# Seven chunks of a block multiplied by halves of TensorE's rows

**Trace summary.** The page is one execution under the profiler, slowest core; times in us unless marked ns, Lnnn a source line. Parts: engine busy times, 40 slices in busy tenths (PEclk is TensorE's granted clock), DMA queues, the critical chain, the costliest instruction groups (busy, mean ns, idle before and its releaser), DMA issues.

```text
span 689.6 us, 10127 instructions
## 1 busy us (share of the span) xinstructions
PE 682.4 (99%) x3102; PEld 560.9 (81%) x3102; DVE 555.1 (80%) x1057; ACT 391.1 (57%) x534; POOL 15.2 (2%) x35
## 2 busy tenths in 40 slices
PE   9999999999999999999999999999999999999997
PEld 5688888888888888888888888888888878888885
DVE  5786779669866976886697679679988999999996
ACT  4897443642553364245427433753887677777774
POOL 0100000000000000000000000000002000000000
PEclk9999999999999999999999999999999999999999
DMA  8996443453346244434524543585689989999951
GB/s 317 397 333 209 150 156 119 156 173 120 129 142 196 94 152 152 152 102 172 183 91 152 162 149 115 175 296 168 217 325 388 317 279 411 409 410 410 410 233 30
DMA packets 47543, 150.85 MB, mean 219 GB/s; under 512 B 5104, under 2 KB 9360, under 8 KB 47520
## 3 DMA queue, kind: packets, MB, share of 16 engines
q1 hardware_dynamic: 46144, 146.30, 59.7%
q0 software_dynamic: 1376, 4.29, 1.7%
HBM read 144.27 MB, written 6.29 MB: 218 GB/s over the span
## 4 chain that ended last, share of the span: by engine, by line
PE 93%; DMA 2%; DVE 2%; SPq 1%; ACT 1%; issue 1%; DVEq 0%; ACTq 0%
PE bank L913 28%; PE bank L915 28%; PE bank L914 28%; PE bank L969 2%; DMA adj_raw<-adj_t 2%; PE bank L956 2%; PE bank L955 2%; PE bank L958 2%; PE bank L983 1%; DVE adj_lo L621 1%; PE bank L976 1%; SPq L241 0%; PE bank L1066 0%; SPq L249 0%; DVE staged L723 0%
## 5 line engine op out<-in xcount | busy, mean ns | idle before, releaser
L621 DVE TENSOR_TENSOR adj_lo<-adj_raw,adj_hi 128x1024 fp32r<-128x1024 f32 x212 | 255.0, 1220 | 41.8 <-ACT adj_hi L404 38.3
L404 ACT ACTIVATE adj_hi<-adj_raw 128x1024 fp32r<-128x1024 f32 x172 | 181.2, 1063 | 148.9 <-PE bank L915 148.0
L913 PE MATMUL bank<-adj_hi,h_hi 128*128 128x512 f32 x504 | 199.7, 396 | 0.9 <-DVE adj_lo L621 0.6
L915 PE MATMUL bank<-adj_hi,h_lo 128*128 128x512 f32 x504 | 196.4, 390 | 0.0
L914 PE MATMUL bank<-adj_lo,h_hi 128*128 128x512 f32 x504 | 196.2, 389 | 0.0
L913 PEld LDWEIGHTS bank<-adj_hi,h_hi 128*128 128x128 f32 x504 | 94.7, 188 | 21.5 <-DVE adj_lo L621 1.2
L915 PEld LDWEIGHTS bank<-adj_hi,h_lo 128*128 128x128 f32 x504 | 94.6, 188 | 19.9
L914 PEld LDWEIGHTS bank<-adj_lo,h_hi 128*128 128x128 f32 x504 | 94.7, 188 | 18.5
L913 PE MATMUL bank<-adj_hi,x_hi 128*128 128x512 f32 x248 | 96.9, 391 | 0.1
L915 PE MATMUL bank<-adj_hi,x_lo 128*128 128x512 f32 x248 | 96.6, 389 | 0.0
L914 PE MATMUL bank<-adj_lo,x_hi 128*128 128x512 f32 x248 | 96.5, 389 | 0.0
(11 more groups left out here) (108 smaller groups left out, 570.7 us busy)
## 6 DMA issues: line engine op xcount, KB each, us to landing
adj_raw<-adj_t SPq DMA_DIRECT2D x216, 512.0 KB, 4.3
more_raw<-adj_t SPq DMA_DIRECT2D x40, 512.0 KB, 8.7
staged<-x SPq DMA_DIRECT2D x8, 256.0 KB, 11.5
x_kept<-x_new POOLq DMA_DIRECT2D x8, 256.0 KB, 2.8
node_b_kept<-node_b_new POOLq DMA_DIRECT2D x8, 256.0 KB, 3.2
x<-x_kept SPq DMA_DIRECT2D x8, 256.0 KB, 4.0
node_b<-node_b_kept SPq DMA_DIRECT2D x8, 256.0 KB, 4.7
y<-x SPq DMA_DIRECT2D x3, 512.0 KB, 9.4
```

The source lines that it names most:

```text
L404: nc.scalar.activation(adj_hi[:, c % RING, :], adj_raw[:, c % RAW_RING, :], ACT.Copy).then_inc(hi_ready, 1)
L621: nc.vector.tensor_tensor(adj_lo[:, c % RING, :], adj_raw[:, c % RAW_RING, :] if raw is None else raw, adj_hi[:, c % RING, :].bitcast(F32) ...
L913: nc.tensor.matmul(acc, hi, right_hi, start=start, stop=False)
L915: return nc.tensor.matmul(acc, lo, right_hi, start=False, stop=stop)
```

**Old kernel.**

| | before |
|---|---|
| median of 3 runs | 691.3 us |
| profiled execution, time | 691.22 us |
| profiled execution, span | 689.6 us |
| TensorE (PE) busy | 682.4 us, 99% |
| VectorE (DVE) busy | 555.1 us, 80% |
| ScalarE (ACT) busy | 391.1 us, 57% |
| DMA, mean over the span | 219 GB/s |
| granted TensorE clock | 0.998 of full |

**Reference program.**

```python
def _cxin_conv(x, a, eps, W, b):
    ax = a @ x
    h = ax + (1.0 + eps[0]) * ax
    for i in range(L):
        h = jax.nn.relu(h @ W[i].T + b[i])
    return h
...
h = jnp.maximum(_layernorm(x, axis=-1), 0.0)
x = x + (concat(_cxin_conv(h, adj), _cxin_conv(x2, adj)) @ Wm.T + bm)   # layer 0
h = jnp.maximum(_layernorm(x, axis=-1), 0.0)
node = h @ W1
hw = jnp.einsum('nc,kcf->nkf', h, W2)
z = adj @ jnp.einsum('nk,nkf->nf', node, hw)
x = x + jax.nn.relu(z + node @ b)                                       # layer 1
```

**Change tried.** Chunks 8 to 14 of the first block are multiplied by `both_by_halves`. Each product over 128 rows of the contraction becomes two over 64 rows, on the lower and the upper half of the rows, with h on one half and x2 on the other, and then swapped. The halves with `half == 0` add to banks 0 and 1, the others to banks 2 and 3. Behind chunk 14 ScalarE copies banks 2 and 3 to SBUF (`take_low`), and behind chunk 15 each copy is added to bank 0 or 1 by a product with the identity in float32 (`add_low`). A small product moves from bank 2 to bank 4.

```diff
--- before.py
+++ after.py
@@ -25,6 +25,8 @@
 FIRST_PASS = {"mlp": (1, 2, 3), "merge": 5, "residual": 5, "root": 6, "scale": 7, "normalize": 7, "turn": 8, "aux": 9, "pair": lambda n: 10 + n // 3}
 SECOND_PASS = {"mlp": (3, 5, 7), "merge": 8, "residual": 9, "root": 10, "scale": 10, "normalize": 12, "turn": 14, "aux": 16, "pair": lambda n: 17 + n * 4 // 3}
 OPEN = 3
+
+BY_HALVES = range(8, 15)
 
 PAIR_SPLIT_AT = (3, 5, 7, 9)
 
@@ -160,6 +162,7 @@
         x2_raw = staged
 
         late_psums = [staged[:, n, :].rearrange("p (k f) -> p k f", k=QK) for n in range(2)]
+        low_sums = [h2t_f32[:], node_b_new[:].rearrange("p t d -> p (t d)")]
         square_raw = act_f32[:].rearrange("p b n -> p (b n)")[:, 0:SQUARE]
 
         bank = [ctx.enter_context(nc.psum_tensor(f"bank{n}", [P, BLOCK], F32)) for n in range(8)]
@@ -168,6 +171,7 @@
         acc_y = [bank[1], bank[0]]
         acc_open = [bank[0], bank[1], bank[2]]
         mlp_acc = [bank[2], bank[3]]
+        acc_low = [bank[2], bank[3]]
         pair_acc = bank[4:8]
         merged, turned = bank[4], bank[5]
         out_acc = [bank[6], bank[7]]
@@ -205,6 +209,7 @@
         act_f32_ready = [sem(f"act{n}_f32_ready") for n in range(BRANCHES)]
         act_hi_ready = [sem(f"act{n}_hi_ready") for n in range(BRANCHES)]
         act_lo_ready = [sem(f"act{n}_lo_ready") for n in range(BRANCHES)]
+        low_out = sem("low_out")
         mlp_done = [sem(f"mlp{n}_done") for n in range(BRANCHES)]
         merge_done = sem("merge_done")
         x0_ready = sem("x0_ready")
@@ -520,6 +525,11 @@
                 nc.scalar.activation(pair_hi[:, n * BLOCK:(n + 1) * BLOCK], x2_raw[:, n, :],
                                      ACT.Copy).then_inc(pair_hi_ready, 1)
 
+            def take_low():
+                sc.wait_ge(chunk_used, BY_HALVES[-1] + 1)
+                for br in range(BRANCHES):
+                    nc.scalar.activation(low_sums[br], acc_low[br][:], ACT.Copy).then_inc(low_out, 1)
+
             def square_hi_part():
                 sc.wait_ge(square_in, 16)
                 nc.scalar.activation(square_hi[:], square_raw, ACT.Copy).then_inc(square_hi_ready, 1)
@@ -528,14 +538,14 @@
                 sc.wait_ge(small_in, 16)
                 nc.scalar.activation(aux_w[:, D:AUX], small[:, 0:K], ACT.Copy)
                 sc.wait_ge(w1b_done, 1)
-                nc.scalar.activation(aux_w[:, 0:D], bank[2][:, 0:D], ACT.Copy).then_inc(aux_w_ready, 1)
+                nc.scalar.activation(aux_w[:, 0:D], bank[4][:, 0:D], ACT.Copy).then_inc(aux_w_ready, 1)
 
             work = plan([(4, lambda: x2_hi_part(2)), (4, lambda: h_hi_part(2)), (5, lambda: x2_hi_part(3)),
                          (6, lambda: h_hi_part(3)), (7, lambda: x2_hi_part(4)), (7, lambda: root(2, batch_tiles(2))),
                          (8, lambda: h_hi_part(4)), (9, lambda: x2_hi_part(5)), (10, lambda: h_hi_part(5)),
                          (11, lambda: x2_hi_part(6)), (12, lambda: h_hi_part(6)),
                          (13, lambda: x2_hi_part(7)), (14, lambda: h_hi_part(7)),
-                         (14, square_hi_part), (15, aux_weights)])
+                         (14, square_hi_part), (15, aux_weights), (15, take_low)])
             x2_hi_part(0)
             root(0, batch_tiles(0))
             h_hi_part(0)
@@ -914,12 +924,12 @@
                 nc.tensor.matmul(acc, hi, right_lo, start=False, stop=False)
                 return nc.tensor.matmul(acc, lo, right_hi, start=False, stop=stop)
 
-            def times_adj(acc, hi, lo, c, slot):
+            def times_adj(acc, hi, lo, c, slot, last=True):
                 for n in range(PER_CHUNK):
                     k = c * PER_CHUNK + n
                     cols = slice(n * BLOCK, (n + 1) * BLOCK)
                     done = exact(acc[:], hi[:, k, :], lo[:, k, :], adj_hi[:, slot, cols], adj_lo[:, slot, cols],
-                                 start=(k == 0), stop=(k == NODE_TILES - 1))
+                                 start=(k == 0), stop=last and k == NODE_TILES - 1)
                 return done
 
             def first_pass_chunk(blk, c, before=None):
@@ -946,6 +956,33 @@
                     pe.wait_ge(h_lo_ready, c // 2 + 1)
                 done = times_adj(acc_h, h_hi, h_lo, c, c % RING)
                 done.then_inc(chunk_used, 1)
+
+            def both_by_halves(c):
+
+
+                pe.wait_ge(lo_ready, c + 1)
+                pe.wait_ge(x2_lo_ready, c // 2 + 1)
+                pe.wait_ge(h_lo_ready, c // 2 + 1)
+                for n in range(PER_CHUNK):
+                    k = c * PER_CHUNK + n
+                    cols = slice(n * BLOCK, (n + 1) * BLOCK)
+                    begin = c == BY_HALVES[0] and n == 0
+                    end = c == BY_HALVES[-1] and n == PER_CHUNK - 1
+                    for product, (part, right) in enumerate(((0, adj_hi), (0, adj_lo), (1, adj_hi))):
+                        for swap in range(2):
+                            for half in range(2):
+                                rows_of = slice(half * P // 2, (half + 1) * P // 2)
+                                left = ((h_hi, h_lo), (x2_hi, x2_lo))[half ^ swap][part]
+                                acc = (acc_h, acc_x2)[half ^ swap] if half == 0 else acc_low[half ^ swap]
+                                done = nc.tensor.matmul(acc[:], left[rows_of, k, :], right[rows_of, c % RING, cols],
+                                                        start=half == 1 and begin and product == 0,
+                                                        stop=half == 1 and end and product == 2)
+                done.then_inc(chunk_used, 1)
+
+            def add_low(br):
+
+                pe.wait_ge(low_out, br + 1)
+                return nc.tensor.matmul((acc_h, acc_x2)[br][:], ident[:], low_sums[br], start=False, stop=True)
 
             def mlp_layer(b, layer):
                 for br in range(BRANCHES):
@@ -1029,14 +1066,21 @@
                 for c in chunks:
                     plain_h(c)
             for c in range(PLAIN, CHUNKS - 1):
+                if c in BY_HALVES:
+                    both_by_halves(c)
+                    continue
                 first_block_x2(c)
                 first_block_h(c)
                 if c == 6:
 
                     pe.wait_ge(basis_in, 16)
-                    nc.tensor.matmul(bank[2][:, 0:D], basis[:, D:D + P], basis[:, 0:D], start=True,
+                    nc.tensor.matmul(bank[4][:, 0:D], basis[:, D:D + P], basis[:, 0:D], start=True,
                                      stop=True).then_inc(w1b_done, 1)
-            first_pass_chunk(0, CHUNKS - 1)
+            pe.wait_ge(lo_ready, CHUNKS)
+            times_adj(acc_h, h_hi, h_lo, CHUNKS - 1, (CHUNKS - 1) % RING, last=False)
+            add_low(0).then_inc(acc_h_done, 1)
+            times_adj(acc_x2, x2_hi, x2_lo, CHUNKS - 1, (CHUNKS - 1) % RING, last=False)
+            add_low(1).then_inc(chunk_used, 1)
             pe.wait_ge(square_lo_ready, 1)
             pe.wait_ge(merge_in, 16)
             pe.wait_ge(aux_w_ready, 1)
```

**Forecast.** TensorE, busy for 99% of the span, was taken to bound the kernel where the change acts. The terms 1.3 + 1.8 + 1.2 - 0.6 = 3.7 us gave 695.0 us, range 693.2 to 701.0; slower had chance 0.90.

**After the run.** Run time stayed within half a per cent, up by 0.49%.

The kernel with the change takes 695.01 us, the median of 4 runs between 694.51 and 695.47; the kernel before took 691.36 us beside it. The medians lie 3.65 us apart, a ratio of 1.0053; the ratio on record is 1.0049, with a 95% interval from 1.0037 to 1.0062. Both say slower. The forecast was 695.0 us.

The account below looks back on a forecast made before the run.

Parts of the forecast that it names:

- The late start of chunk 8: Chunk 8: all of it now waits for h_lo, where x2 products used to run first; 1.3 us of cover lost.
- The pairs of half products: Chunks 8 to 14: 84 pairs run side by side at 0.213 to 0.227 us each, gaining 0 to 1.2 us.
- the forecast's estimate for 512 columns at 2.4 GHz: Chunks 8 to 14: a pair costs at best 0.213 us, against 0.227 us for one whole product.
- The identity products: Two float32 products added on TensorE, two records each: 0.89 us apiece, 1.8 us added for both.
- TensorE's idle time behind chunk 14: ScalarE's low copies, chunk copies and h-sum copies outlast TensorE's own 4.5 us of work; TensorE idles some 1.2 us more.
- That nothing later gives the loss back: After the changed stretch: the 3.7 us sum of the terms stays in full to the kernel's end.

**Why the prediction was right, and where two of its terms were not.**

The total was right: 695.0 us forecast, 695.01 measured. That it is right to the digit is luck: of its four terms two were right, and two errors of 0.6 and 0.7 us cancelled.

The main cause of the loss is two new waits: TensorE waits for VectorE's h_lo in chunk 8, and behind chunk 14 for ScalarE's copies, which outlast even the two identity products that were added to TensorE's work. The changed products themselves cost almost nothing. By the first x product of the next block the kernel is 3.75 us behind the one before (60.34 against 56.59 us), and the spans end 3.7 us apart. 1.47 us of it have arisen when chunk 15 starts and 2.28 us between there and that product. In the forecast's terms that is 1.47 + 0 + 1.74 + 0.54 us, where it had 1.3 - 0.6 + 1.8 + 1.2.

- **The late start of chunk 8 (forecast 1.3 us): right.** Before, the x2 products of chunk 8 ran while VectorE made h_lo; now a chunk needs both branches, and TensorE sat idle for 1.64 us until h_lo was ready at 34.19 us. The six x2 products that no longer fill that wait are 6 x 0.227 = 1.36 us, and the first product behind it started 0.11 us later than before. With chunk 8 back in whole rows, x2 first, the wait was gone, and the next block's x products came 0.71 us earlier; the median of that kernel, 694.82 us, is too near 695.01 to show it.
- **The pairs of half products (forecast a gain of 0.6 us, between 0 and 1.2): mis-sized.** They overlap: h and x2 start 0.06 us apart in the first of six pairs, and the six start in 1.36 us, 0.227 us a pair, to the digit what one product over 128 rows takes. The 0.014 us by which that exceeds the forecast's estimate for 512 columns at 2.4 GHz stayed. Chunks 8 to 14 took 19.28 us by halves and 19.16 us when each pair was one whole product with the same banks and waits. The Trainium skill, page "TensorEngine Tiling (Array Packing)", section Key Properties, says that different tiles can run in parallel and that a change of the tiling mode drains the engine. The trace agrees with the first: 168 half products in 19.28 us are 0.115 us each. On the second it shows 0.32 us between the starts of the last half product and the first whole one, where 0.227 is usual.
- **The identity products (forecast 1.8 us): right in size, but not what set the end.** They measure 0.87 us each, 1.74 us for both. But leaving them out and nothing else moved the next block by nothing: from chunk 15 to its x products there were 6.74 us without them and 6.73 with them, and the median was 695.96 us, no lower than 695.01. The wait of TensorE for ScalarE grew from 0.47 to 2.21 us instead. The forecast's own figures say as much: it let ScalarE end 1.1 us behind all of TensorE's work. Its sum adds TensorE's new work to its new idle time, which is sound for the end but does not tell what taking one of them away returns.
- **TensorE's idle time behind chunk 14 (forecast 1.2 us on top): right in kind, mis-sized.** Two chains run side by side there. TensorE has 12 products and two identity products, about 4.6 us. ScalarE has two copies of the low banks, three chunk copies, two of which had been made ahead of time before the change, and two copies of the h sum. The forecast made ScalarE's chain 4.3 + 1.3 = 5.6 us; it took 5.1 us (53.72 to 58.80). It had added up whole durations, while each copy starts before the one ahead of it is over: the low copies are 0.49 us apart, not 0.6, and the chunk copies 0.95, not 1.04. It also took nothing off for the 0.24 us that TensorE had waited at this point before the change (from 54.63 + 0.227 to 55.10 us). ScalarE ended last, at 58.80 us, and 2.28 us came of it instead of the 3.0 of both terms.

TensorE's chain ended only some 0.6 us ahead of ScalarE's, so shortening either alone returns at most that, as far as was tried. With both the low copies and the identity products out, 2.14 of the 2.28 us went, and the kernel took 692.76 us. Taken away in another order, the 2.28 us divide differently. With the low copies moved behind two of the chunk copies 0.61 us went, and TensorE's own chain became the later one. Then the identity products were worth 1.28 us (693.43 us against 694.95), though they had been worth nothing before. The low copies were worth another 0.25, and 0.14 us remain, near what a few slower first products cost: the first whole product behind the halves takes 0.33 us to the next (53.61 to 53.94), not 0.227.

That nothing later gives the loss back held for the change itself: 3.75 us at 60 us and 3.7 us at the end. It does not hold for every small gain. The 0.7 us won by leaving chunk 8 whole had shrunk to 0.1 us by 669 us; 0.6 us went between 574 and 669 us, where in the windows from 580 us on the DMA engines move 409 GB/s at full share. 0.34 us of it are one wait of TensorE for a split chunk, which the changed kernel does not have, and ScalarE's copies just ahead wait for transfers. They begin 0.3 us later than in the changed kernel (582.78 against 582.47 us), although TensorE was earlier:

```profile
582.78 1.07 ACT L415 ACTIVATE adj_hi<-adj_raw 128x1024 fp32r<-128x1024 f32 x1 [1.49 <-DMA adj_raw<-adj_t]
...
585.16 0.50 PE L923 MATMUL bank<-adj_hi,h_hi 128*128 128x512 f32 x1 [0.34 <-DVE adj_lo L631]
```

That the DMA engines are the limit there was read from these rows and the windows, and not tried.

Open stays why two of four runs without the identity products took 696.7 and 697.0 us, while the profiled one took 695.2 us.

**What to carry to other kernels.**

Cutting a full product into halves of the contraction and running the halves side by side gained nothing here, 0.227 us for a pair as for the whole product; what it adds, the further banks and their sums, has to be priced against that. Where two engines each get new work between the same two points, draw both chains to the common end, from start to start and not by whole durations. The later one sets the end, and shortening the other returns nothing, whatever its size in the sum. Look also for copies that were made ahead of time and are now blocked behind a copy that must wait. And before two branches are joined in one loop, look at which of them was covering a wait of the other.

**What the runs showed that was not expected.**

The half products hid nothing of the 0.014 us between the 0.227 us from start to start and the forecast's estimate of 0.213 us for 512 columns at 2.4 GHz, although two row halves with separate weights were in flight.

The start of chunk 8 depends on when h_lo is ready, and that differed between kernels whose code is the same up to there: TensorE started at 34.33 (twice), 34.52, 34.58, 34.94 and 35.10 us in six of them. Each has one trace, so that this is chance from execution to execution is likely but not shown; the four runs of the changed kernel alone spread over 1.0 us. Together with the time from chunk 15 to x this gives each of these spans within 0.1 us from that of the changed kernel, for instance 693.3 + (35.10 - 34.33) = 694.1 us for the whole rows in four banks. So a difference of medians under about 0.7 us between these kernels says little, while the distances within one trace agree to about 0.1 us.
